# Attention's x turned by VectorE and four DMAs a batch instead of by TensorE

## The chip, the cores and the metric

The kernel runs on one core of a Trainium2 chip. The metric is device time in microseconds. Three runs of the kernel before took 1876.1 us in the median (1875.33 to 1876.7). TensorE is called PE here as in the profile, VectorE DVE, ScalarE ACT, GpSimd POOL, and SyncE SP; SP issues all DMAs.

## The reference

The kernel computes one block of 16 sequences (batches) of 512 tokens with 512 features, all in fp32: an attention of 16 heads with a gate, and a gated feed-forward part (FFN).

```
x = x + tanh(g_xattn) * attention(Q=layernorm(x), K=ctx, V=ctx)     # causal, 16 heads of 32
x = x + tanh(g_ffn)   * ffn(layernorm(x))
attention: q = Q @ Wq.T + bq;  k, v likewise from ctx;  softmax(q k.T * scale, causal) @ v;  @ Wo.T + bo
ffn: xr, xk = mixes of each token with the one before it
     sigmoid(xr @ W_r.T) * (square(relu(xk @ W_k.T)) @ W_v.T)
```

## The kernel before

Every fp32 product is made of three fp32r products of high and low parts (`exact_product`, L37 to 44): high by high, low by high, high by low (the three lines L41 to L43 of the profile). So each operand of a projection is first split: a high part is rounded to fp32r (a copy on ACT), and the low part is the original minus the high part.

The order of all work is written out by hand. Attention is cut into slots: slot i (0 to 258) handles head i of the 256 (16 batches of 16 heads); within batch b, s = i mod 16. In a slot PE makes the scores of head i (`scores`, three parts), the transposed probabilities of head i-3 (`probabilities`, three parts, LAG = 3), every fourth slot the values of four heads (`values`, for slots 0, 4, 8, 12 of a batch), and in between, by the table WORK, pieces of projections: of this batch (`q1 2` is chunk 2 of q's group 1), of the batch before (`o2- 01`) and of the batch after (`q0+ 01`). DVE finds the row minima of the negated scores (`maximum`, L1089, four a slot), ACT takes the exponentials (L692, three a slot), POOL masks the diagonal blocks (L484, L488) and adds the blocks up (L495, L498, L501), all of head i-3 in slot i. Each engine runs its own list in order; semaphores join them. On POOL, what a slot has besides its head stands ahead of the masks and sums of that slot.

For batch b+1 the layernorm statistics are taken in slots 3 and 4 of batch b, applied by ACT in slots 6 and 7 (`apply_layernorm`, L632). Then the normalised x has to be turned, so that features lie on partitions:

- PE turns it in 16 transposes of 128x128 (`transpose_x`, L1572, WORK's `x0+` to `x3+`, slots 10 and 11), 4 to each of four PSUM tiles.
- ACT copies each tile's high part to `xT[0]` (`high_part_x`, L646, slots 10 and 11).
- DVE forms the low part `xT[1]` from PSUM (`low_part_x`, L1067, slots 10 and 11).
- PE's first q projection of the next batch, `q0+ 01` in slot 12, waits for all four low parts (`project_q`, semaphore `xt_low`); the one before that uses them is `values` of slot 12.

In slot 12 POOL forms four low parts of the turned context (`low_part_c`, L553), for which `k0+` waits in slot 13. In slots 2 and 3 POOL adds the bias of the output projection to the four row blocks of the residual (`add_residual_bias`, L506), which lie in `x_io`; DVE's `add_output` (L1131) adds the projections to them in slots 6, 7, 10 and 12.

In the FFN the x of batches 3 to 15 is already turned by DVE and DMAs (`turn_x`, L1055, and `move_x`, L329): DVE transposes blocks of 32x32, reading rows of contiguous elements, and 16 DMAs put the blocks in place.

Of the kernel before, what the change touches and what calls it, by code (L numbers as in the profile page):

```python
# [7 lines left out]
ALU = mybir.AluOpType  # L8
# [5 lines left out]
P = 128  # L14
# [32 lines left out]
def gated_layer(nc, x, ctxT, mask, g_xattn, wqT, bq, wkT, bk, wvT, bv, woT, bo, g_ffn, ffn_wT, mu_k, mu_r, x1, mask_bias, out):  # L47
# [38 lines left out]
    with ExitStack() as ctx:  # L86
# [20 lines left out]
        tiles = sb("tiles", [P, T, D])  # L107
        x_io = sb("x_io", [P, T, D])
# [57 lines left out]
        x_loaded = sem("x_loaded")  # L166
        bn_done, ln_stats, ln_step, ln_applied = sem("bn_done"), sem("ln_stats"), sem("ln_step"), sem("ln_applied")
# [21 lines left out]
        res_loaded = sem("res_loaded")  # L189
# [73 lines left out]
        def bank_before(name, b):  # L263
            if b == 0 and name in FIRST:
                return FIRST[name]
            while True:
                name, back = BEFORE[name]
                b += back
                if 0 <= b < B:
                    return name, b  # L270
                if b < -2:
                    return None
# [11 lines left out]
        x_blocks = x_io[:].rearrange("p t d -> p (t d)").rearrange("p (n m c) -> p n m c", m=T, c=SIDE)  # L284
# [9 lines left out]
        def _(sp):  # L294
            def load_x(b):
# [6 lines left out]
                elif b == B + 2:  # L302
                    sp.wait_ge(xt_done, T * b)
                elif b == B + BY_DMA:
                    sp.wait_ge(o_done, T * B)
                elif b == B + BY_DMA + 1:
                    sp.wait_ge(xt_done, T * (b - 1))
# [4 lines left out]
                if b >= B + BY_DMA:  # L312
                    for a in range(QUARTERS):
                        here = x1[b - B, P * a:P * a + P].rearrange("(m c) d -> c m d", c=SIDE)
                        sp.dma_start(natural[b][SIDE * a:SIDE * a + SIDE], here).then_inc(x_mix_loaded[b % 2], 16)
                else:
                    here = (x[b] if b < B else x1[b - B]).rearrange("(t p) d -> p t d", p=P)
                    sp.dma_start(tiles[:] if b <= B else x_in[:], here).then_inc(x_loaded, 16)
# [12 lines left out]
            def load_c(b, k):  # L331
                sp.wait_ge(xt_done, T * b + k + 1)
# [37 lines left out]
            def load_residual(b):  # L370
                for m in range(T if b > 0 else 0):
                    sp.wait_ge(x1_stored[m], 16 * b)
                sp.dma_start(x_io[:], x[b].rearrange("(t p) d -> p t d", p=P)).then_inc(res_loaded, 16)

            def store_x1(b, m):
                sp.wait_ge(o_added, T * b + m + 1)
                sp.dma_start(x1[b, P * m:P * m + P], x_io[:, m, :]).then_inc(x1_stored[m], 16)
# [22 lines left out]
            def slot(i):  # L400
# [4 lines left out]
                if has_prev and s == 1:  # L405
                    load_residual(b - 1)
# [71 lines left out]
        def _(pool):  # L478
# [25 lines left out]
            def add_residual_bias(b, m):  # L504
                pool.wait_ge(res_loaded, 16 * (b + 1))
                nc.gpsimd.tensor_tensor(x_io[:, m, :], x_io[:, m, :], bo_gated[:], ALU.add).then_inc(res_ready, 1)  # L506
# [48 lines left out]

            def low_part_ffn(n, name, k):
# [9 lines left out]
            def slot(i):  # L566
                b, s = divmod(i, H)
                has_prev, has_next = 0 <= b - 1 < B, b >= 0 and b + 1 < B
                if s in (2, 3) and 0 <= b - 1 < B - 1:
                    add_residual_bias(b - 1, 2 * (s - 2))  # L570
# [1215 lines left out]
```

## Time and profile before

| | |
|---|---|
| median of 3 runs | 1876.1 us |
| the profiled execution, and the span in its trace | 1877.37 us, 1875.6 us |
| busy share of the span | PE 98%, DVE 73%, POOL 61%, ACT 57% |
| attention (256 slots) | to about 1335 us of the span |
| PE transposes of x, attention | 16 batches x 16, the first batch's ahead of the slots |
| mean granted clock | 0.996 |

Times in the trace are from the span's start. A row gives an engine's instruction with its start, its duration, its line of the kernel, what it writes and reads, and in brackets the idle time before it with what ended that. PE's matmuls overlap in their records, so the distance from one start to the next says how much of PE's time one takes. The batches of attention repeat every 81.2 us nearly to the hundredth, so one batch stands for all; the rows are of the batch whose slot 8 begins at 712.0 us (slot 9 at 717.4, slot 10 at 722.3, slot 11 at 727.7, slot 12 at 732.2).

### The profile page before, as it was taken

To read this page: it belongs to the slowest core of one execution; us is meant where nothing else is said; L and a number is where in the kernel's file an instruction comes from. 1 tells how busy PE (TensorE), PEld (TensorE's weight loads), DVE (VectorE), ACT (ScalarE), POOL (GpSimd) and SP (SyncE) were. 2 spreads that over 40 slices of the span, in tenths; PEclk is the share of its full clock that TensorE was granted. 3 is DMA by queue.
4 is the path that set the end of the run, shared out by engine and by line. 5 is a ranking of instruction groups with operands and counts; after the bars stand their busy time and mean duration, and the time that the engine had idled before them with its cause. 6 is when DMAs were issued, how large, how long until landed. Compare 5 with 4: busy or idle time off the path is not lost.

```text
span 1875.6 us, 35183 instructions
## 1 busy us (share of the span) xinstructions
PE 1843.8 (98%) x10928; PEld 1449.0 (77%) x10928; DVE 1372.9 (73%) x3732; ACT 1069.8 (57%) x2055; POOL 1142.2 (61%) x1833
## 2 busy tenths in 40 slices
PE   6999999999999999999999999999999999999999
PEld 5677777777777777777777777777678888888887
DVE  6776777677676777677677677767688787888864
ACT  5655555565555556555565555556575555656562
POOL 2777777777677777767777777776652423233231
PEclk9999999999999999999999999999999999999999
DMA  7555465445546545554645556465244535353421
GB/s 220 105 133 129 125 159 122 129 122 143 132 113 163 124 119 127 143 148 100 163 114 124 134 130 156 114 159 141 68 135 124 146 108 162 100 149 112 140 86 68
DMA packets 159801, 243.32 MB, mean 130 GB/s; under 512 B 22752, under 2 KB 51424, under 8 KB 158848
## 3 DMA queue, kind: packets, MB, share of 16 engines
q1 hardware_dynamic: 159616, 241.07, 49.7%
q8 instruction: 89, 1.46, 0.4%
q14 instruction: 96, 0.79, 0.2%
HBM read 92.06 MB, written 33.59 MB: 67 GB/s over the span
## 4 chain that ended last, share of the span: by engine, by line
PE 94%; DVE 3%; issue 1%; DMA 1%; POOL 0%; ACT 0%; SPq 0%; DVEq 0%; ACTq 0%
PE proj_ps L41 15%; PE proj_ps L42 15%; PE proj_ps L43 15%; PE score_ps L1446 10%; PE prob_ps L1470 8%; PE value_ps L1489 8%; PE score_ps L41 3%; PE score_ps L43 3%; PE score_ps L42 3%; PE sum_ps L1497 2%; PE sum_ps L43 1%; PE sum_ps L41 1%; PE sum_ps L42 1%; PE value_ps L41 1%; PE value_ps L43 1%; PE value_ps L42 1%
## 5 line engine op out<-in xcount | busy, mean ns | idle before, releaser
L1089 DVE CUSTOM_DVE_ANT_0 score_ps<-score_ps,causal 128x128 f32<-128x128 f32 (+3 forms) x1024 | 488.8, 505 | 291.5 <-PE score_ps L1446 291.4
L692 ACT ACTIVATE probs<-prob_ps 128x512 f32<-128x512 f32 (+1 forms) x768 | 396.1, 528 | 368.6 <-PE prob_ps L1470 184.6
L1446 PE MATMUL score_ps<-k_stack,q_stack 97*128 97x128 f32 (+3 forms) x1024 | 318.9, 353 | 4.5 <-DVE least L1089 3.6
L1470 PE MATMUL prob_ps<-q_stack,k_stack 100*128 100x512 f32 (+3 forms) x1024 | 280.5, 314 | 2.8 <-DMA q_stack<-max_rows 2.7
L563 POOL TENSOR_TENSOR kact<-square,kact 128x512 fp32r<-128x512 f32 x64 | 96.0, 1510 | 306.3 <-ACT kact L778 306.3
L495 POOL TENSOR_TENSOR prob_sum<-probs 128x384 f32<-128x384 f32 x256 | 260.0, 1016 | 0.0
L1446 PEld LDWEIGHTS score_ps<-k_stack,q_stack 97*128 97x128 f32 x1024 | 187.5, 189 | 75.1 <-issue 39.8
L498 POOL TENSOR_TENSOR prob_sum<-prob_sum,probs 128x256 f32<-128x256 f32 x256 | 198.2, 774 | 37.0 <-POOL prob_sum L495 0.4
L1470 PEld LDWEIGHTS prob_ps<-q_stack,k_stack 100*128 100x128 f32 x1024 | 192.0, 191 | 22.3 <-DMA q_stack<-max_rows 3.3
L484 POOL TENSOR_SCALAR_AFFINE_SELECT probs<-probs 128x256 f32<-128x256 f32 x256 | 104.7, 409 | 152.7 <-ACT probs L692 152.7
L488 POOL TENSOR_SCALAR_AFFINE_SELECT probs<-probs 128x256 f32<-128x256 f32 x256 | 106.8, 417 | 125.1 <-ACT probs L692 125.1
L1489 PE MATMUL value_ps<-probs,v 128*32 128x512 f32 (+3 forms) x2048 | 151.1, 436 | 0.0
L1089 DVE DVE_READ_ACCUMULATOR2_ANT least<- 128x1 f32 x1024 | 144.1, 141 | 0.0
L501 POOL TENSOR_TENSOR prob_sum<-prob_sum,probs 128x128 f32<-128x128 f32 x256 | 124.4, 486 | 20.1
L1489 PEld LDWEIGHTS value_ps<-probs,v 128*32 128x32 f32 x2048 | 60.2, 109 | 91.7 <-issue 80.3
L41 PE MATMUL proj_ps<-mix_k_high,ffn_wk_high 128*128 128x512 f32 x256 | 101.5, 396 | 2.1 <-DVE mix_k_low L1165 2.1
L41 PE MATMUL proj_ps<-wv_high,cT_high 128*128 128x512 f32 x256 | 101.6, 397 | 1.6 <-DVE staged L1072 1.6
L41 PE MATMUL proj_ps<-cT_high,wk_high 128*128 128x512 f32 x256 | 102.7, 401 | 0.4 <-DVE wk_low L1136 0.4
L41 PE MATMUL proj_ps<-xT_high,wq_high 128*128 128x512 f32 x256 | 101.8, 398 | 0.5 <-DVE wq_low L1136 0.5
L42 PE MATMUL proj_ps<-wv_low,cT_high 128*128 128x512 f32 x256 | 101.0, 395 | 0.0
L42 PE MATMUL proj_ps<-mix_k_low,ffn_wk_high 128*128 128x512 f32 x256 | 100.8, 394 | 0.0
L42 PE MATMUL proj_ps<-cT_low,wk_high 128*128 128x512 f32 x256 | 100.8, 394 | 0.0
(180 smaller groups left out, 4665.2 us busy)
## 6 DMA issues: line engine op xcount, KB each, us to landing
k_stack<-staged SPq DMA_DIRECT2D x384, 128.0 KB
q_stack<-staged SPq DMA_DIRECT2D x384, 128.0 KB, 3.1
x_io<-in_x SPq DMA_DIRECT2D x16, 1024.0 KB, 7.9
x<-x_io SPq DMA_DIRECT2D x64, 256.0 KB, 3.1
res<-x SPq DMA_DIRECT2D x64, 256.0 KB, 3.4
out_x<-res SPq DMA_DIRECT2D x64, 256.0 KB, 5.4
tiles<-in_x SPq DMA_DIRECT2D x15, 1024.0 KB, 5.4
tiles<-in_ctxT SPq DMA_DIRECT2D x60, 256.0 KB, 3.9
```

Source lines behind the costliest of these rows:

```text
L41: nc.tensor.matmul(out, s_high, m_high, start=first and n == steps[0], stop=False)
L42: nc.tensor.matmul(out, s_high, m_low, start=False, stop=False)
L43: done = nc.tensor.matmul(out, s_low, m_high, start=False, stop=last and n == steps[-1])
L488: nc.gpsimd.affine_select(out=pair, in_=pair, compare_op=ALU.is_ge, fill=0.0, base=0, pattern=[[0, 2], [1, P]], channel_multiplier=-1).the ...
L495: nc.gpsimd.tensor_tensor(total, here[:, P:S], here[:, PT_AT[1]:PT_AT[1] + LATE], ALU.add).then_inc(summed, 1)
L498: nc.gpsimd.tensor_tensor(total[:, P:LATE], total[:, P:LATE], here[:, PT_AT[2]:PT_AT[2] + 2 * P], ALU.add).then_inc(summed, 1)
L501: nc.gpsimd.tensor_tensor(total[:, 2 * P:LATE], total[:, 2 * P:LATE], here[:, PT_AT[3]:PT_AT[3] + P], ALU.add).then_inc(summed, 1)
L692: nc.scalar.activation(probs[:, u % RING, lo:hi], prob_ps[(3 * u + c) % 2][:, 0:hi - lo], ACT.Exp, scale=SCALE).then_inc(exp_done, 1)
L1089: nc.vector.tensor_tensor_reduce(out=here, in0=here, in1=causal[:, LATE - P * t:S], scale=-1.0, scalar=3e38, op0=ALU.add, op1=ALU.min, acc ...
L1446: last = nc.tensor.matmul(here[:, at:at + P * (t + 1)], q_stack[n][0:MASK_ROW + 1, j, P * t:P * t + P], k_stack[n][0:MASK_ROW + 1, j, 0:P ...
L1470: last = nc.tensor.matmul(here[:, at:at + width], k_stack[n][0:ROWS, j, P * k:P * k + P], q_stack[n][0:ROWS, j, P * k:S], start=True, stop ...
L1489: nc.tensor.matmul(value_ps[DH * j:DH * j + DH, P * k:S], v[:, value_block(b, g), k, at:at + DH], probs[:, (HG * G + j) % RING, PT_AT[k]:P ...
```

## The change

For batches 1 to 15 PE no longer turns x (batch 0's and the FFN's transposes on PE stay). Instead:

1. x is loaded by four DMAs, so that each quarter of 32 partitions holds 128 consecutive tokens, and it lies in a new tensor `turning`, beside which 128 more columns a token block are free.
2. In slot 8 of the batch before, DVE turns it by four block transposes (`turn_normalised`), each of 128x512 elements; features of one 32x32 block are read with a step of four elements. Each writes where the one before has read.
3. In slot 9 SP issues four DMAs (`move_normalised`), each of which takes 32 partitions of `turning` and puts them on 128 partitions of the room of `xT`'s low part, 256 KB each in rows of 2 KB. They wait for the turns and for the last q projection of this batch.
4. ACT copies the high parts from there (slots 10 and 11, as before), and POOL, which takes over from DVE, forms the low parts in place, two ahead of slot 11's masks and two ahead of slot 12's context parts.
5. PE reads `xT` in four pieces of 128 columns (`by_quarters`).
6. `x_io` has three row blocks instead of four; row block 2 takes block 0's place, is loaded in slot 8, and POOL adds its bias in slot 10 instead of slot 3 (but for the last batch, whose block 2 lies in `turning`). The context's loads wait for the four moves instead of PE's transposes.

```diff
+            def move_normalised(b):
+                sp.wait_ge(ln_turned, K * b)
+                sp.wait_ge(q_done, K * b)
+                for a in range(QUARTERS):
+                    sp.dma_start(quarter(x_room[1], a), turning[SIDE * a:SIDE * a + SIDE, :, 0:D]).then_inc(ln_moved[a], 16)
...
+                if has_prev and s == 8:
+                    load_residual(b - 1, 2)
+                if has_next and s == 9:
+                    move_normalised(b + 1)
...
+            def low_part_x(b, m):
+                pool.wait_ge(xt_high, T * b + m + 1)
+                nc.gpsimd.tensor_tensor(quarter(xT[1], m), quarter(x_room[1], m), quarter(xT[0], m).bitcast(F32), ALU.subtract
+                                        ).then_inc(xt_low, 1)
...
+                if s == 10 and 0 <= b - 1 < B - 1:
+                    add_residual_bias(b - 1, 2)
...
+                if has_next and s == 11:
+                    low_part_x(b + 1, 0)
+                    low_part_x(b + 1, 1)
                 if has_next and s == 12:
+                    low_part_x(b + 1, 2)
+                    low_part_x(b + 1, 3)
                     for k in range(K):
                         low_part_c(b + 1, k)
...
+                    act.wait_ge(ln_moved[m], 16 * b)
                     act.wait_ge(q_done, K * b)
+                    nc.scalar.copy(quarter(xT[0], m), quarter(x_room[1], m)).then_inc(xt_high, 1)
...
+            def turn_normalised(b, k):
+                dve.wait_ge(ln_applied, T * (b + 1))
+                wait(dve, ln_turned, K * (b - 1) + k)
+                nc.vector.transpose(out=turning[:, :, P * k:P * k + P].rearrange("p g (m c) -> p m g c", c=SIDE),
+                                    in_=tiles[:, :, P * k:P * k + P].rearrange("p m (c g) -> p m g c", c=SIDE)
+                                    ).then_inc(ln_turned, 1)
...
-                if has_next and s == 11:
-                    low_part_x(b + 1, 2)
+                if has_next and b >= 0 and s == 8:
+                    for k in range(K):
+                        turn_normalised(b + 1, k)
...
-                if g == 1 and b + 1 < B:
-                    pe.wait_ge(xt_low, T * (b + 2))
...
-                                     lambda k: [part[:, k, :] for part in xT], [k], k == 0, k == K - 1)
+                                     lambda k: [by_quarters(part, k) for part in xT], [k], k == 0, k == K - 1)
```

POOL from the last sum of slot 10 to the first mask of slot 12, before:

```order
L501 TENSOR_TENSOR prob_sum<-prob_sum,probs 128x128 [waits summed]
L484 AFFINE_SELECT probs<-probs 128x2x128 [waits exp_done]
L488 AFFINE_SELECT probs<-probs 128x256 [waits exp_done]
L495 TENSOR_TENSOR prob_sum<-probs 128x384 [waits masked]
L498 TENSOR_TENSOR prob_sum<-prob_sum,probs 128x256 [waits summed,masked]
L501 TENSOR_TENSOR prob_sum<-prob_sum,probs 128x128 [waits summed]
L553 TENSOR_TENSOR cT_low<-tiles,cT_high 128x512 [waits c_high] x4
L484 AFFINE_SELECT probs<-probs 128x2x128 [waits exp_done]
```

The same place with the change (`xT_room_low` is the room that the moves fill, `turning` holds the context by then):

```order
L543 TENSOR_TENSOR prob_sum<-prob_sum,probs 128x128 [waits summed]
L600 TENSOR_TENSOR xT_low<-xT_room_low,xT_high 128x512 [waits xt_high] x2
L526 AFFINE_SELECT probs<-probs 128x2x128 [waits exp_done]
L530 AFFINE_SELECT probs<-probs 128x256 [waits exp_done]
L537 TENSOR_TENSOR prob_sum<-probs 128x384 [waits masked]
L540 TENSOR_TENSOR prob_sum<-prob_sum,probs 128x256 [waits summed,masked]
L543 TENSOR_TENSOR prob_sum<-prob_sum,probs 128x128 [waits summed]
L600 TENSOR_TENSOR xT_low<-xT_room_low,xT_high 128x512 [waits xt_high] x2
L595 TENSOR_TENSOR cT_low<-turning,cT_high 128x512 [waits c_high] x4
L526 AFFINE_SELECT probs<-probs 128x2x128 [waits exp_done]
```

Two low parts stand ahead of slot 11's masks and sums, and two more behind these and ahead of the context's four.

DVE in slot 8 and at the start of slot 9 with the change (`ISA` with `score_ps` is one `maximum`, `ISA least` its accumulator read); without it the row of transposes is missing and nothing else:

```order
L1154 ISA score_ps,least<-score_ps,causal 128x256
L1154 ISA least 128x1
L1131 STREAM_TRANSPOSE turning<-turning 128x4x4x32 [waits ln_turned,ln_applied] x4
L1154 ISA score_ps,least<-score_ps,causal 128x384 [waits scores_done]
L1154 ISA least 128x1
L1154 ISA score_ps,least<-score_ps,causal 128x512 [waits scores_done]
L1154 ISA least 128x1
L1174 TENSOR_TENSOR sum_ps<-sum_ps,inverse 128x512 [waits inverted]
```

The four turns stand behind the second `maximum` of slot 8 and ahead of the third.

## Rows read from the trace of the kernel before

**Rows 1.** The page: busy time, share of the span and instructions of each engine.

```profile
PE 1843.8 (98%) x10928; PEld 1449.0 (77%) x10928; DVE 1372.9 (73%) x3732; ACT 1069.8 (57%) x2055; POOL 1142.2 (61%) x1833
```

**Rows 2.** Timeline of PE, slots 9 to 12: start, us, engine, line, what, count.

```profile
718.45 0.39 PE L43 MATMUL proj_ps<-xT_high,wq_low 128*128 128x512 f32 x1
...
721.47 0.28 PE L1470 MATMUL prob_ps<-q_stack,k_stack 100*128 100x256 f32 x1
...
722.75 0.60 PE L1572 MATMUL proj_ps<-ident,tiles 128*128 128x128 f32 x4
...
723.55 0.30 PE L1455 MATMUL sum_ps<-ident_parts,split_max 128*16 128x128 f32 x1
...
727.31 0.60 PE L1572 MATMUL proj_ps<-ident,tiles 128*128 128x128 f32 x4
727.66 0.48 PE L1446 MATMUL score_ps<-k_stack,q_stack 97*128 97x128 f32 x2
...
728.21 0.60 PE L1572 MATMUL value_ps<-ident,tiles 128*128 128x128 f32 x4
728.57 0.42 PE L1446 MATMUL score_ps<-k_stack,q_stack 97*128 97x384 f32 x1
...
736.81 0.39 PE L41 MATMUL proj_ps<-xT_high,wq_high 128*128 128x512 f32 x1
737.04 0.40 PE L42 MATMUL proj_ps<-xT_low,wq_high 128*128 128x512 f32 x1
```

**Rows 3.** Timeline of POOL, slots 4, 9, 10 and 12.

```profile
691.10 2.53 POOL L506 TENSOR_TENSOR x_io<-x_io,bo_gated 128x512 f32<-128x512 f32 x2
...
722.24 0.41 POOL L488 TENSOR_SCALAR_AFFINE_SELECT probs<-probs 128x256 f32<-128x256 f32 x1 [0.68 <-ACT probs L692]
...
724.58 0.46 POOL L501 TENSOR_TENSOR prob_sum<-prob_sum,probs 128x128 f32<-128x128 f32 x1
725.66 0.41 POOL L484 TENSOR_SCALAR_AFFINE_SELECT probs<-probs 128x256 f32<-128x256 f32 x1 [0.62 <-ACT probs L692]
...
734.34 2.97 POOL L553 TENSOR_TENSOR cT_low<-tiles,cT_high 128x512 fp32r<-128x512 f32 x2
738.36 2.60 POOL L553 TENSOR_TENSOR cT_low<-tiles,cT_high 128x512 fp32r<-128x512 f32 x2 [1.04 <-ACT cT_high L685]
```

**Rows 4.** Timeline of PE at 1.2 GHz: two matmuls of the FFN's k.

```profile
1322.22 0.63 PE L41 MATMUL proj_ps<-mix_k_high,ffn_wk_high 128*128 128x512 f32 x1
1322.64 0.63 PE L42 MATMUL proj_ps<-mix_k_low,ffn_wk_high 128*128 128x512 f32 x1
```

**Rows 5.** Timeline of PE: its three longest idle stretches after 20 us.

```profile
25.68 0.50 PE L41 MATMUL proj_ps<-wv_high,cT_high 128*128 128x512 f32 x1 [1.56 <-DVE staged L1072]
...
1308.69 0.51 PE L1470 MATMUL prob_ps<-q_stack,k_stack 100*128 100x512 f32 x1 [2.00 <-DMA q_stack<-max_rows]
...
1318.86 0.50 PE L41 MATMUL proj_ps<-mix_k_high,ffn_wk_high 128*128 128x512 f32 x1 [1.73 <-DVE mix_k_low L1165]
```

**Rows 6.** Busy time by stretch and, behind the engines, the granted clock.

```profile
1310.00:1316.00 6.00, 4.64 (x12) 3.19 (x11) 5.93 (x15) 3.16 (x6) 5.92 (x7) 0.50 0.01 3
1320.00:1323.00 3.00, 3.00 (x9) 2.49 (x8) 2.31 (x5) 2.52 (x6) 2.29 (x2) 0.50 0.01 3
20.00:28.00 8.00, 5.94 (x25) 4.29 (x24) 6.60 (x11) 7.15 (x15) 0.26 (x1) 1.00 0.38 91
```

**Rows 7.** Timeline of DVE, slot 8.

```profile
713.02 0.14 DVE L1089 DVE_READ_ACCUMULATOR2_ANT least<- 128x1 f32 x1
716.24 0.57 DVE L1089 CUSTOM_DVE_ANT_0 score_ps<-score_ps,causal 128x384 f32<-128x384 f32 x1 [3.07 <-PE score_ps L1446]
```

**Rows 8.** Line L1055, the FFN's block transposes: duration ns min/median/max.

```profile
L1055 DVE STREAM_TRANSPOSE x_io<-wo_room_high x28: 662/711/715, 1403.9 to 1798.2; 128x512 f32<-128x512 f32 x28
```

**Rows 9.** Timeline of PE: slot 9's first scores.

```profile
717.40 0.39 PE L1446 MATMUL score_ps<-k_stack,q_stack 97*128 97x128 f32 x2
```

**Rows 10.** The page's DMA issues: count, KB each, us from issue to landing.

```profile
x_io<-in_x SPq DMA_DIRECT2D x16, 1024.0 KB, 7.9
...
tiles<-in_ctxT SPq DMA_DIRECT2D x60, 256.0 KB, 3.9
```

More of the change, by code:

```diff
@@ L106, in gated_layer @@
         ident = sb("ident", [P, P])
-        tiles = sb("tiles", [P, T, D])
-        x_io = sb("x_io", [P, T, D])
+        turning = sb("turning", [P, T, P + D])
+        tiles = turning[:, :, P:P + D]
+        x_io = sb("x_io", [P, 3, D])
         staged, square = shared_room(nc, ctx, [P, 4, S], "staged", "square")
@@ L166, in gated_layer @@
         x_loaded = sem("x_loaded")
+        ln_turned, ln_moved = sem("ln_turned"), [sem(f"ln_moved{a}") for a in range(QUARTERS)]
         bn_done, ln_stats, ln_step, ln_applied = sem("bn_done"), sem("ln_stats"), sem("ln_step"), sem("ln_applied")
@@ L188, in gated_layer @@
         attn_high, attn_low = sem("attn_high"), sem("attn_low")
-        res_loaded = sem("res_loaded")
+        res_loaded = [sem(f"res_loaded{m}") for m in range(T)]
         res_ready, o_added = sem("res_ready"), sem("o_added")
@@ L268, in bank_before @@
                 b += back
-                if 0 <= b < B:
+                if 0 <= b < B and (name[0] != "x" or b == 0):
                     return name, b
@@ L331, in load_c @@
             def load_c(b, k):
-                sp.wait_ge(xt_done, T * b + k + 1)
+                for a in range(QUARTERS):
+                    sp.wait_ge(ln_moved[a], 16 * b)
                 sp.dma_start(tiles[:, k, :], ctxT[b, P * k:P * k + P]).then_inc(c_loaded[k], 16)
@@ L368, in stack_maxima, with load_residual @@
                              .rearrange("r j (t p) -> r (j t) p", p=P), max_rows[:]).then_inc(max_stacked[n][a], 16)
[L370 to L373, printed above, removed]
+            def load_residual(b, m):
+                if m == 2 and b < B - 1:
+                    sp.wait_ge(x1_stored[0], 16 * (b + 1))
+                elif m == 2:
+                    for n in range(QUARTERS):
+                        sp.wait_ge(ln_moved[n], 16 * (B - 1))
+                elif b > 0:
+                    sp.wait_ge(x1_stored[2 if m == 0 else m], 16 * b)
+                elif m < 2:
+                    sp.wait_ge(mask_stored, 16)
+                sp.dma_start(x_row(b, m), as_row(x[b, P * m:P * m + P], b, m)).then_inc(res_loaded[m], 16)
             def store_x1(b, m):
                 sp.wait_ge(o_added, T * b + m + 1)
-                sp.dma_start(x1[b, P * m:P * m + P], x_io[:, m, :]).then_inc(x1_stored[m], 16)
+                sp.dma_start(as_row(x1[b, P * m:P * m + P], b, m), x_row(b, m)).then_inc(x1_stored[m], 16)
             def load_ffn(name):
@@ L835, in third @@
                     copy_v(b + 1, s - 14)
-                if has_next and s == 10:
+                if has_next and b >= 0 and s == 10:
                     high_part_x(b + 1, 1)
@@ L861, in fourth @@
                     high_part_attn((i - VALUES) // HG)
-                if has_next and s == 10:
+                if has_next and b >= 0 and s == 10:
                     high_part_x(b + 1, 2)
@@ L1050, in turn_x @@
                 if j == BY_DMA:
-                    for n in range(T):
-                        dve.wait_ge(x1_stored[n], 16 * B)
+                    dve.wait_ge(o_done, T * B)
                 else:
@@ L1253, in fourth @@
                     correct((i - VALUES) // HG)
-                if has_next and s == 10:
-                    low_part_x(b + 1, 1)
                 if has_prev and s == 10:
```

80 lines of the change are left out of this document (48 added, 32 removed).

## The prediction

> **What bounds the kernel now.** I read the busy shares first: PE is busy for 1843.8 of the span's 1875.6 us and no other engine is above 73% [rows 1]. Then I read PE's timeline over slots 9 to 12 of one batch [rows 2]: matmul follows matmul without a bracket, so nothing is waited for, and whatever is taken off PE shortens the batch, as long as nobody makes PE wait in its place. So the question is not what the removed work costs but whether its new makers are in time. For that I read POOL's and DVE's timelines in the same slots [rows 3, 7], looking for the point up to which each is tied to PE and for its slack behind that point.
>
> The profiled execution took 1877.37 us, 1.8 more than its span and 1.3 more than the median of the three runs. I sum against 1877.4 and take 1.3 off at the end.
>
> **What is removed from PE.** The two transpose groups of slot 10 occupy PE from 722.75 to 723.55, those of slot 11 from 727.31 to 727.66 and from 728.21 to 728.57 [rows 2]: 0.80 + 0.35 + 0.36 = 1.51 us a batch. Fifteen batches lose them: 22.7 us, the most that the change can give.
>
> **What is added to DVE.** Four block transposes of 128x512 in slot 8. The FFN's take 0.71 us each [rows 8], so four take 2.84. In that slot DVE has finished its second minimum at 713.02 and waits 3.07 us for PE, which is making the values [rows 7]. Four fit with 0.2 us to spare, if the reading step of four elements costs nothing; the FFN's read contiguous rows, so no row here shows that step. From below they cost nothing; from above I take double, 1.42 each. Then they need 5.7 us, and the third minimum (716.24, ending at 716.81) comes 2.6 us late. PE's next scores, which need its PSUM bank, stand at 717.40 [rows 9], 0.6 us behind it: PE would wait 2.0 us a batch, 30 us in all. I take the nearest row, 0.71, thus nothing. The low parts that DVE loses in slots 10 and 11 give nothing back, since PE does not wait for DVE there.
>
> The Trainium skill's page "SBUF — State Buffer" (section "Door 1: The DMA port swizzle") says that SBUF is read in lines of 16 bytes and that each access which crosses to a new line pays. A step of four fp32 elements meets a new line at every element, so by that rule the turns run slower than the FFN's. Which of the two holds, no row of before shows; the rule's side is the doubled price above.
>
> **What is added to SP and the DMA queues.** Four moves of 256 KB a batch. They wait for the last q projection of the batch (its last step starts at 718.45 [rows 2]) and go out in slot 9 from about 718.9, ahead of the stacking of q, which waits for a low part formed later than that. Moves of 256 KB land in 3.9 us in the context's rows, and 1 MB in one issue in 7.9 us [rows 10]. So the quarters land between 722.8 and 726.8. ACT's high parts follow in slots 10 and 11, and POOL wants the first of them at 729.5 (below). I cost the moves at nothing; at the late end ACT, which stands in order, would delay slot 10's exponentials by about 1 us, and POOL with them: 15 us in all. The residual's third block and x's four loads go out slots ahead of use. Reading xT in four pieces of 128 columns changes no count of columns; I cost it at nothing.
>
> **What is added to POOL, the term that decides.** In slot 9 POOL's second mask waits for ACT's exponential of the probabilities that PE makes at 721.47, and starts at 722.24 [rows 2, 3]. From there POOL is tied to PE no more, it only works down its list, and at the end of it PE waits. The list of slots 9 to 12 up to the last low part:
>
> - Slot 9's rest: 722.24 to 725.04 (724.58 + 0.46), 2.80 us [rows 3].
> - The bias of row block 2, new in slot 10: 2.53 / 2, thus 1.26, to 726.30. Before, POOL waited here until 725.66 [rows 3].
> - Slot 10's masks and sums: 0.4 for the first mask and 2.80 as in slot 9, 3.2, to 729.5. ACT has slot 10's exponentials ready by then.
> - Two low parts: the context's, of the same size and kind, take 2.60 the two, or 2.97 the two where another engine's work lies beside them [rows 3]. To 732.1.
> - Slot 11's masks and sums, 3.2, to 735.3.
> - Two low parts, 2.60, to 737.9; with one lengthening of 0.4 on the way, 738.3. I take 738.1.
>
> PE reached its first q projection of the next batch at 736.81 [rows 2]; with 1.51 less in front of it it reaches it at 735.3. It needs all four low parts. So it stands still for 2.8 us a batch, and starts 1.3 us later than before: the 1.51 us are gone and 1.3 lost on top. Fifteen batches: +19.5 us (between +1.0 and +1.7 each, 15 to 26). Behind the stall I see nothing late next: the context's four low parts take POOL 5.2 us more, and until PE asks for the last of them it has the q pieces, slot 13's scores and three pieces of k to do; POOL falls in step with PE again where it waits for the exponentials after slot 0's values.
>
> **The clock after the stall.** In before's trace PE's idle stretches of 2.00 us and 1.73 us [rows 5] are followed by stretches at half the granted clock, 1310 to 1316 and 1320 to 1323 us, while after 1.56 us at 25.7 the clock stayed full [rows 6]: 2.4 GHz falls to 1.2. At half, the start of one matmul follows the last by 0.42 us, at full by 0.23 [rows 2, 4], so 3 us at half lose 1.4 us of work and 6 us lose 2.8. The new idle stretch of 2.8 us is longer than all three. Bounds: no fall at all, 0; a long fall each time, 42 us. I take a fall of some 3 us in two batches of three: 15 x 2/3 x 1.5 = +15 us. PE has the whole batch to do after the stall, so this is lost.
>
> **Sum.** 1877.4 + 19.5 + 15 = 1911.9, less 1.3: **1911 us**, slower by 35.
>
> **The rivals.**
>
> 1. *The stall without the clock.* The idle stretch costs only itself: 1877.4 + 19.5 - 1.3 = 1896 us. For it: one idle stretch of 1.56 us left the clock alone. Against: both longer ones did not.
> 2. *The turns read slowly.* DVE becomes late in slot 8, PE waits 2.0 us there, and POOL, tied to PE's slot 9, comes as much later, so the two waits add up: 1911 + 30 = 1941 us. Point from which it decides: above about 0.9 us a turn (3.07 + 0.6 over four). Late moves belong beside it: 1911 + 15 = 1926.
> 3. *Faster: POOL's low parts are in time.* This needs POOL's list to be 2.8 us shorter than I read it, in 15.9 us of work; PE then keeps the 22.7 us: 1877.4 - 22.7 - 1.3 = 1853 us. For it: the spans on POOL are called rough by the page, and DVE lies less beside POOL in slots 10 and 11 than before. Against: POOL's rows repeat to a few hundredths from batch to batch, and nothing shortens slots 9 to 11. Break-even is at 1.3 us less.
> 4. *No change,* if POOL's list is some 1.3 us shorter and the clock stays: 1876.
>
> **How the numbers follow.** The forecast with most of the clock's falls: 0.50. Rival 1: 0.18. Rival 2 with the late moves: 0.22. Rival 3: 0.07. Rival 4: 0.03. Rivals 1 and 2 and the forecast all come out slower, so slower has 0.90, faster 0.07. About 0.2% (3.8 us) is what a measurement of this kernel can tell from no change. The range goes from the stall's lower end without the clock (1876 + 15) to rival 2 (1941) with a little more: 1889 to 1945. It leaves out rivals 3 and 4 and the tail of rival 2.
>
> **What would show it.** Right: in the profile after, 15 idle stretches of PE of about 2.8 us ahead of the line L41 group with xT_high, released by POOL's line of xT_low; POOL without an idle bracket from slot 9's second mask to the context's parts; a batch of some 82.5 us where the clock stays and 84 where it falls; granted clock below 0.99 in the mean. The stream transposes on turning at 0.71 us and the third minimum of slot 8 still released by PE show DVE's step right; a row over 0.9 us and scores released by DVE show rival 2. Wrong altogether: a batch of 79.7 us and q projections that wait for nothing. It would also be wrong if the exponentials of slot 10 waited for the moves' landing, and POOL for ACT there.

## The result and the profile after

The changed kernel takes 1923.7 us (median of 5 runs, 1920.6 to 1925.9), where the kernel before takes 1876.7. The ratio is 1.0251 with a 95% interval of 1.0236 to 1.0265: slower by 47 us. The profiled execution took 1922.3 us, its span 1920.6, 45.0 more than before's span.

PE has lost its transposes and is busy for 3.7 us less than in [rows 1]; its idle time has grown by 48.7 us. POOL's busy time is up by 70.9 us, DVE's by 39.9.

```profile
PE 1840.1 (96%) x10688; PEld 1424.8 (74%) x10688; DVE 1412.8 (74%) x3732; ACT 1073.8 (56%) x2055; POOL 1213.1 (63%) x1893
```

Where PE stands still is read from the groups of the same page. Behind the second bar is the idle time just before the group, then what ended most of it.

```profile
L1506 PE MATMUL score_ps<-k_stack,q_stack 97*128 97x128 f32 (+3 forms) x1024 | 320.0, 354 | 19.5 <-DVE least L1154 18.4
L1530 PE MATMUL prob_ps<-q_stack,k_stack 100*128 100x512 f32 (+3 forms) x1024 | 282.3, 316 | 16.5 <-DMA q_stack<-max_rows 16.4
...
L41 PE MATMUL proj_ps<-xT_high,wq_high 128*128 128x512 f32 x256 | 103.6, 405 | 20.9 <-POOL xT_low L600 20.1
...
xT_room_low<-turning SPq DMA_DIRECT2D x60, 256.0 KB, 4.7
```

The last row is the new move, which lands in 4.7 us in the median. The same groups in the page of the kernel before:

```profile
L1446 PE MATMUL score_ps<-k_stack,q_stack 97*128 97x128 f32 (+3 forms) x1024 | 318.9, 353 | 4.5 <-DVE least L1089 3.6
L1470 PE MATMUL prob_ps<-q_stack,k_stack 100*128 100x512 f32 (+3 forms) x1024 | 280.5, 314 | 2.8 <-DMA q_stack<-max_rows 2.7
...
L41 PE MATMUL proj_ps<-xT_high,wq_high 128*128 128x512 f32 x256 | 101.8, 398 | 0.5 <-DVE wq_low L1136 0.5
```

So three waits have grown: for the minima on DVE, for the row maxima that a DMA brings, and for the low parts on POOL, which nothing waited for before (the 0.5 us there was for a weight's low part).

The period, from slot 8's first scores to those of the next batch, was 81.2 us. It is now 83.5 to 84.0 in ten of fourteen periods and 84.3 to 86.4 in the other four. I follow one batch (slot 8 starts at 736.81). First PE: the rows with a bracket, slot 9's last probabilities (747.30, which answer to 721.47 in [rows 2]) and those of slot 10 (751.49); the last row answers to 736.81 there.

```profile
743.27 0.50 PE L1506 MATMUL score_ps<-k_stack,q_stack 97*128 97x128 f32 x2 [0.90 <-DVE least L1154]
...
747.30 0.28 PE L1530 MATMUL prob_ps<-q_stack,k_stack 100*128 100x256 f32 x1
...
751.49 0.28 PE L1530 MATMUL prob_ps<-q_stack,k_stack 100*128 100x256 f32 x1
...
753.90 0.50 PE L1530 MATMUL prob_ps<-q_stack,k_stack 100*128 100x512 f32 x1 [0.52 <-DMA q_stack<-max_rows]
...
764.03 0.47 PE L41 MATMUL proj_ps<-xT_high,wq_high 128*128 128x512 f32 x1 [1.44 <-POOL xT_low L600]
```

The rows of [rows 2, 9] that answer to these have no bracket. Two stretches tell the loss: from slot 8's start to slot 9's last probabilities 10.49 us against 9.48 before (+1.0), and from there to the first q projection 16.73 against 15.34 (+1.39, 721.47 to 736.81 in [rows 2]). Together 2.4 us a batch, 36 in fifteen.

The first of the two is DVE's. Its timeline in slot 8 answers to [rows 7].

```profile
737.84 0.14 DVE L1154 DVE_READ_ACCUMULATOR2_ANT least<- 128x1 f32 x1
737.84 4.87 DVE L1131 STREAM_TRANSPOSE turning<-turning 128x512 f32<-128x512 f32 x4
742.62 0.54 DVE L1154 CUSTOM_DVE_ANT_0 score_ps<-score_ps,causal 128x384 f32<-128x384 f32 x1
743.07 0.14 DVE L1154 DVE_READ_ACCUMULATOR2_ANT least<- 128x1 f32 x1
```

Four turns take 4.87 us where the wait had 3.07. The third minimum has no bracket any more: it is late, and PE's next scores with it. By line, the turns take 1.14 us in the median, the FFN's in [rows 8] 0.71.

```profile
L1131 DVE STREAM_TRANSPOSE turning<-turning x60: 1096/1138/1171, 64.2 to 1246.4; 128x512 f32<-128x512 f32 x60
```

The second stretch is POOL's. This is the list of the prediction, from slot 9's second mask to the end of the low parts; it answers to [rows 3].

```profile
748.07 0.41 POOL L530 TENSOR_SCALAR_AFFINE_SELECT probs<-probs 128x256 f32<-128x256 f32 x1 [1.16 <-ACT probs L750]
...
750.83 1.29 POOL L548 TENSOR_TENSOR x_io<-x_io,bo_gated 128x512 f32<-128x512 f32 x1
752.06 0.41 POOL L526 TENSOR_SCALAR_AFFINE_SELECT probs<-probs 128x256 f32<-128x256 f32 x1
752.42 0.41 POOL L530 TENSOR_SCALAR_AFFINE_SELECT probs<-probs 128x256 f32<-128x256 f32 x1
...
755.18 2.54 POOL L600 TENSOR_TENSOR xT_low<-xT_room_low,xT_high 128x512 fp32r<-128x512 f32 x2
...
759.61 1.27 POOL L540 TENSOR_TENSOR prob_sum<-prob_sum,probs 128x256 f32<-128x256 f32 x1
760.96 0.46 POOL L543 TENSOR_TENSOR prob_sum<-prob_sum,probs 128x128 f32<-128x128 f32 x1
761.37 2.52 POOL L600 TENSOR_TENSOR xT_low<-xT_room_low,xT_high 128x512 fp32r<-128x512 f32 x2
763.84 5.06 POOL L595 TENSOR_TENSOR cT_low<-turning,cT_high 128x512 fp32r<-128x512 f32 x4
```

No bracket stands behind 748.07; the context's low parts begin 15.77 us later. The prediction had 15.9. SP shows the order in which the transfers go out: the four moves, q's stacking, and only then the row maxima that PE waits for at 753.90.

```profile
744.78 4.20 SPq L345 DMA_DIRECT2D xT_room_low<-turning  x4
749.08 2.33 SPq L370 DMA_DIRECT2D q_stack<-staged  x3
751.50 0.67 SPq L395 DMA_DIRECT2D q_stack<-max_rows  x1
752.21 1.83 SPq L379 DMA_DIRECT2D k_stack<-staged  x3
754.21 1.93 SPq L361 DMA_DIRECT2D turning<-in_ctxT  x4
```

Issuing the four moves takes SP 4.20 us, while the four loads of the context, also of 256 KB each, take 1.93. So the row maxima go out 4.20 us behind slot 9's last probabilities (747.30). Before it was 2.70 us behind 721.47:

```profile
724.17 0.65 SPq L367 DMA_DIRECT2D q_stack<-max_rows  x1
```

### The profile page after: what moved, and what is told of

It reads as the page before. It is cut to its first block, busy times and chain, and to the rows that moved or that the text cites. A ratio compares the mean times of both kernels' runs of the same rounds, so it can differ in the third digit from the quotient of the medians.

```text
span 1920.6 us, 35003 instructions
## 1 busy us (share of the span) xinstructions
PE 1840.1 (96%) x10688; PEld 1424.8 (74%) x10688; DVE 1412.8 (74%) x3732; ACT 1073.8 (56%) x2055; POOL 1213.1 (63%) x1893
## 3 DMA queue, kind: packets, MB, share of 16 engines
q8 instruction: 87, 1.43, 0.3%
## 4 chain that ended last, share of the span: by engine, by line
PE 75%; DVE 8%; POOL 6%; SPq 5%; DMA 3%; issue 2%; ACT 1%; DVEq 0%; ACTq 0%; POOLq 0%
PE proj_ps L41 13%; PE proj_ps L42 13%; PE proj_ps L43 13%; PE score_ps L1506 8%; PE prob_ps L1530 6%; PE value_ps L1547 4%; DVE turning L1131 3%; PE score_ps L41 3%; PE score_ps L42 3%; PE score_ps L43 3%; POOL xT_low L600 2%; SPq L345 2%; DMA turning<-in_ctxT 2%; PE sum_ps L42 1%; PE sum_ps L43 1%
## 5 line engine op out<-in xcount | busy, mean ns | idle before, releaser
L1506 PE MATMUL score_ps<-k_stack,q_stack 97*128 97x128 f32 (+3 forms) x1024 | 320.0, 354 | 19.5 <-DVE least L1154 18.4
L1530 PE MATMUL prob_ps<-q_stack,k_stack 100*128 100x512 f32 (+3 forms) x1024 | 282.3, 316 | 16.5 <-DMA q_stack<-max_rows 16.4
L41 PE MATMUL proj_ps<-xT_high,wq_high 128*128 128x512 f32 x256 | 103.6, 405 | 20.9 <-POOL xT_low L600 20.1
L42 PE MATMUL proj_ps<-xT_low,wq_high 128*128 128x512 f32 x256 | 101.5, 396 | 0.0
L41 PE MATMUL proj_ps<-wo_high,attn_high 128*128 128x512 f32 x248 | 100.0, 403 | 1.5
```

Of the source, the lines that this page charges most:

```text
L41: nc.tensor.matmul(out, s_high, m_high, start=first and n == steps[0], stop=False)
L42: nc.tensor.matmul(out, s_high, m_low, start=False, stop=False)
L1506: last = nc.tensor.matmul(here[:, at:at + P * (t + 1)], q_stack[n][0:MASK_ROW + 1, j, P * t:P * t + P], k_stack[n][0:MASK_ROW + 1, j, 0:P ...
L1530: last = nc.tensor.matmul(here[:, at:at + width], k_stack[n][0:ROWS, j, P * k:P * k + P], q_stack[n][0:ROWS, j, P * k:S], start=True, stop ...
```

## The experiments

Theory A: two waits in series set the loss, DVE's turns that read with a step (+1.0 us a batch) and POOL's list (+1.4). Its rivals: one of them is a shadow of the other, so that mending one gives nothing; or the moves on SP are to blame. The edits are shown against the changed kernel where nothing else is said, and cut to the lines that matter (`...`). Ratios are to the kernel before, run again beside each (1877.6 to 1878.4 us); their intervals reach 2 to 5 us to either side.

**The bias addition back in slot 9**

```diff
-                if s == 10 and 0 <= b - 1 < B - 1:
+                if s == 9 and 0 <= b - 1 < B - 1:
                     add_residual_bias(b - 1, 2)
```

> The changed kernel with one line moved: POOL adds the bias of row block 2 ahead of slot 9's masks, where POOL waits 1.66 us for ACT in two pieces, instead of slot 10's. Theory (POOL's list from slot 9's second mask to the fourth low part of x decides when q of the next batch starts): the list is 1.26 us shorter, PE's wait ahead of that q falls from 1.44 us to about 0.2, 15 batches give 19 us: 1905 us. Rival (the four moves land late and hold ACT's high parts, and POOL only follows): POOL has the same last low part, no change, 1923.

Measured: 1924.0 us (1922.2 to 1931.3), ratio 1.0252 (1.0232 to 1.0273). A miss. POOL's timeline in slots 9 and 10 of one batch shows why.

```profile
752.29 1.29 POOL L548 TENSOR_TENSOR x_io<-x_io,bo_gated 128x512 f32<-128x512 f32 x1
...
758.59 0.41 POOL L530 TENSOR_SCALAR_AFFINE_SELECT probs<-probs 128x256 f32<-128x256 f32 x1 [1.02 <-ACT probs L750]
```

With 1.29 us less on its list in slot 10, POOL waits 1.02 us for slot 10's exponentials. ACT's timeline of the changed kernel had it already, in its third exponential of slot 10:

```profile
751.80 0.38 ACT L750 ACTIVATE probs<-prob_ps 128x256 f32<-128x256 f32 x1 [0.54 <-PE prob_ps L1530]
```

It starts 0.31 us behind PE's probabilities at 751.49 and ends at 752.18; POOL's second mask stood at 752.42. So the list was only 0.24 us behind there: shortened by more than that, the path to q begins at slot 10's probabilities instead of slot 9's. The time is the rival's, but not for its reason: ACT waits for PE here, not for a move.

**All four low parts in slot 11**

```diff
                 if has_next and s == 11:
-                    low_part_x(b + 1, 0)
-                    low_part_x(b + 1, 1)
+                    for m in range(T):
+                        low_part_x(b + 1, m)
                 if has_next and s == 12:
-                    low_part_x(b + 1, 2)
-                    low_part_x(b + 1, 3)
```

> The changed kernel with all four low parts of x ahead of slot 11's masks and sums on POOL. Theory: the fourth is done 3.2 us earlier, PE's wait of 1.44 us a batch goes wholly, and nothing else becomes late, since slot 11's sums are not wanted before slot 0: 24 us less, about 1899 us; the waits for DVE in slot 8 (0.9 us a batch) stay. Rival (moves and ACT's high parts decide): the third and fourth high part come too late for POOL, it stands idle there, and less than 10 us are won.

Measured: 1905.4 us (1900.6 to 1908.2), 1.0151 (1.0134 to 1.0168). The page's row of the first q projections has no wait for POOL left.

```profile
L41 PE MATMUL proj_ps<-xT_high,wq_high 128*128 128x512 f32 x256 | 101.3, 396 | 0.9 <-DVE wq_low L1199 0.9
```

The period is 82.2 to 82.5 in half of the batches and up to 83.9 in the others, the stretch from slot 8 to slot 9's last probabilities still 10.48 in most. The POOL wait was real and worth 18.3 us, of the 24 expected.

**The turns read without a step.** DVE reads rows of 32 neighbouring elements; the channels then come out in another order, Wq's rows are stored in that order, and batch 0's x is written in it by its normalisation (not shown).

```diff
-    in_=tiles[:, :, P * k:P * k + P].rearrange("p m (c g) -> p m g c", c=SIDE)
+    in_=tiles[:, :, P * k:P * k + P].rearrange("p m (g c) -> p m g c", c=SIDE)
...
-    "wqT": tiles(heads_by_pairs(a["L0_xattn_Wq"])),
+    "wqT": interleaved(tiles(heads_by_pairs(a["L0_xattn_Wq"]))),
```

> The changed kernel with turns that read 32 features next to each other instead of with a step of four; Wq's rows are laid out in the order that this gives, and batch 0's x is written in that order by its normalisation. Theory (the step costs): a turn takes 0.71 us instead of 1.11 to 1.17, DVE's third minimum of slot 8 is in time, PE's wait of 0.9 us there goes, 15 batches give 16 us: 1908 us; POOL's list is as long as before, so PE, which comes earlier, waits longer ahead of q, 2 us or more, and if idle stretches of that length pull the clock down, up to 15 us of it come back. Rival (the turns are long because each waits for the one before, or because of the four-dimensional pattern): 1.1 us a turn as before and 1923.

Measured: 1909.6 us (1907.8 to 1912.0), 1.0169 (1.0154 to 1.0185). By line:

```profile
L1131 DVE STREAM_TRANSPOSE turning<-turning x60: 704/711/714, 64.8 to 1230.9; 128x512 f32<-128x512 f32 x60
```

The same block transposes take 0.71 us, and the stretch to slot 9's last probabilities is back at 9.48. The wait for the low parts stays (17.8 us). The step was worth 14.2 us. The order in which the read pattern nests its dimensions changes together with the step; the two were not tried apart.

**Both**

> Both edits: plain turns, and all four low parts of x ahead of slot 11's masks. Theory: the two waits stand one behind the other and add up, so both gains do: 1924 - 16 - 24 = 1884 us, and less if the rare falls of the clock go too; what is then left of PE's waits is the one for the DMA of the maxima in slot 11 (0.5 us a batch, more when PE comes earlier), which the long issue of the moves on SP makes late. If the waits were one and the same, the two together would give no more than the larger alone, 1899.

Measured: 1887.1 us (1884.7 to 1887.6), 1.0046 (1.0031 to 1.0061). 18.3 and 14.2 add up to 32.5; together they gave 36.6, the same within the intervals. The waits are in series and theory A stands. But with both gone the period is 81.2 to 81.5 in nine of fourteen and up to 82.6 in the others, not the 79.7 that 81.2 less the 1.51 of the transposes would be. The third wait of the page is the largest now:

```profile
L1530 PE MATMUL prob_ps<-q_stack,k_stack 100*128 100x512 f32 (+3 forms) x1024 | 282.7, 317 | 16.2 <-DMA q_stack<-max_rows 16.0
```

**The row maxima ahead of q's stacking**, alone:

```diff
+                if has_next and s == 10:
+                    stack_q(i + 2)
-                if i % HG == 1 and 0 <= i + 3 < N:
+                if i % HG == 1 and 0 <= i + 3 < N and not (has_next and s == 9):
                     stack_q(i + 3)
```

> The changed kernel with the SP queue of slots 9 and 10 reordered: the stacking of q behind the four moves is put behind the maxima's row of slot 10, so that this small DMA goes out some 2.3 us earlier. Theory (PE's wait of 0.5 us for the maxima in slot 11 lies ahead of POOL's last low part, which holds PE anyway): the wait for the maxima goes, the wait ahead of q grows by as much, no change, 1923 us (1918 to 1926). Rival (SP's queue is the bound of the batch: the chain of waits has 5% of SP): 10 us less or more, 1913.

Measured: 1928.0 us (1922.9 to 1934.0), 1.0269 (1.0246 to 1.0293). That is 2 us above the theory's range, and its interval overlaps that of the changed kernel. The wait for the maxima shrinks from 16.5 to 4.6 us, that ahead of q grows from 20.9 to 23.7 and that of the scores from 19.5 to 26.5: nothing is won while POOL's list stands behind it.

**The low parts on DVE again**, the turns and moves as in the changed kernel; POOL's low parts are taken out and these stand in slots 10 and 11 (not shown):

```diff
+            def low_part_moved(b, m):
+                dve.wait_ge(xt_high, T * b + m + 1)
+                nc.vector.tensor_tensor(quarter(xT[1], m), quarter(x_room[1], m), quarter(xT[0], m).bitcast(F32), ALU.subtract
+                                        ).then_inc(xt_low, 1)
```

> The changed kernel with the low parts of x formed by VectorE again, from the moved x in SBUF, in the places of slots 10 and 11 where the kernel before has them; POOL is out of it. Theory: like all four low parts ahead of slot 11's masks, the wait ahead of q goes wholly (about 20 us, 1905 us), and the turns' 0.9 us in slot 8 stay; DVE, which comes out of slot 8 late, adds some 0.7 us a low part in slots 10 and 11, which can cost PE a few tenths of a us a batch: 1903 to 1912. Rival (moves and high parts hold PE): no change.

Measured: 1901.1 us (1898.4 to 1908.0), 1.0130 (1.0109 to 1.0151), 2 us below the theory's range. It is no dearer on the whole than POOL with a better place (1905.4): a low part takes 0.83 us there in the median, 1.29 on POOL.

**Both repairs and the maxima first**

> Plain turns, all four low parts ahead of slot 11's masks, and the maxima's row ahead of the stacking of q on SP. With POOL and the turns out of the way PE's wait for the maxima in slot 11 (16.2 us in all in the run without this edit) is the largest left. Theory: it goes, less a little that other waits take: 1887 - 12 = 1875 us, level with the kernel before. Rival (the landing of the moved and loaded data holds ACT and with it PE, and the wait for the maxima only shows it first): 1885.

Measured: 1885.6 us (1881.0 to 1888.5), 1.0035 (1.0019 to 1.0051). A miss: the wait for the maxima falls to 6.8 us, but the scores' idle time rises from 4.8 to 14.1. DVE's timeline and then PE's, at the change from slot 10 to 11:

```profile
733.20 0.75 DVE L1196 SCALAR_TENSOR_TENSOR x_io<-proj_ps,gate,x_io 128x512 f32<-128x512 f32 x1 [2.07 <-PE proj_ps L43]
733.86 0.29 DVE L1154 CUSTOM_DVE_ANT_0 score_ps<-score_ps,causal 128x128 f32<-128x128 f32 x1
```

```profile
733.00 0.40 PE L1508 MATMUL score_ps<-k_stack,q_stack 97*128 97x128 f32 x2
...
734.65 0.50 PE L1508 MATMUL score_ps<-k_stack,q_stack 97*128 97x512 f32 x1 [0.61 <-DVE least L1154]
```

DVE's last work of slot 10 is the addition of the output o2, and it waits 2.07 us for PE to make o2. Slot 11's minima stand behind it, and PE waits for them. From the end of o2 (733.00) to these scores PE takes 1.65 us, 0.61 of them the wait. In the kernel before it took 1.76 us, from 727.31 [rows 2] to

```profile
729.07 0.44 PE L1446 MATMUL score_ps<-k_stack,q_stack 97*128 97x512 f32 x1
```

and 0.71 of them were PE's own transposes of slot 11. The removed work had covered a wait.

**The same, with o2 made in one piece later in slot 10**

```diff
-            10: ("x0+,x1+", "o2- 01", "o2- 23,x2+"),
+            10: ("x0+,x1+", "", "o2- 0123,x2+"),
```

> The same with one entry of WORK changed: in slot 10 the whole projection o2 stands behind the last probabilities instead of half ahead of them. Theory: the transposes that were taken out of slot 10 had given DVE the time to free o2's bank; without them PE comes to o2 about 0.4 us too early and waits; with o2 behind the probabilities this wait goes too: 1875 - 6 = 1869 us, faster than the kernel before. Rival (DVE's output addition of slot 10, which waits for o2, and the scores behind it then come late): 1875 or more.

Measured: 1887.1 us (1884.3 to 1887.9), 1.0047 (1.0032 to 1.0062). A miss: the scores of slot 11 still wait 0.61 us in most batches, for DVE is still bound to o2.

Theory B, from these two: what keeps the period at 81.2 is the addition of o2 in slot 10. Rival: DVE and POOL are full there, and every order makes PE wait somewhere.

**The addition of o2 in slot 11, o2 in another bank than o3**, on top of both repairs and the maxima first (the bank's cases for the first batch and the last two are not shown):

```diff
-                if has_prev and s == 10:
+                if has_prev and s == 11:
                     add_output(b - 1, 2)
-                "q3": 0, "k3": 1, "x0": 0, "x1": 2, "x2": 0, "x3": 2, "o2": 1, "o3": 1}
+                "q3": 0, "k3": 1, "x0": 0, "x1": 2, "x2": 0, "x3": 2, "o2": 0, "o3": 1}
-        BEFORE = {"q0": ("x2", 0), "v0": ("q0", 0), "q1": ("v0", 0), "v2": ("q1", 0), "q2": ("v2", 0), "o0": ("q2", 1),
+        BEFORE = {"q0": ("o2", -2), "v0": ("q0", 0), "q1": ("v0", 0), "v2": ("q1", 0), "q2": ("v2", 0), "o0": ("q2", 1),
-                  "k3": ("o1", -1), "o2": ("k3", 1), "o3": ("o2", 0)}
+                  "k3": ("o1", -1), "o2": ("q3", 1), "o3": ("k3", 1)}
```

> This is the version of turn_plain_low_11_maxima_first with one more move: VectorE adds attention's o2 to the residual in slot 11 instead of slot 10, and o2 stands in bank 0 while o3 keeps bank 1, so that o3 need not wait for that addition. Theory (the removed PE transposes had covered VectorE's wait of 2.07 us for o2, and that wait sets the first scores of slot 11): the score wait of 0.61 us a batch goes and with it most of 13.9 us of idle in front of the scores; the period falls from 81.2 to 81.3 us to 80.3 to 80.6, and the time from 1885.6 to 1870 to 1876, level with the kernel before or a little under it. Rival (VectorE's list in slots 8 to 12 is full, and any order of it makes TensorE wait somewhere): the wait turns up in front of another TensorE instruction of slots 11 to 13, the period stays at 81.2, the time at 1884 to 1887.

Measured: 1889.9 us (1886.8 to 1892.6), 1.0062 (1.0049 to 1.0075). Theory B fails, and the rival fits, though the time is 3 us above its range too. The wait for the minima is smaller (scores 9.9 us in all) and the first q projection comes 0.4 to 0.8 us earlier in most batches (14.4 to 14.8 us behind slot 9's last probabilities, 15.2 without the edit). But the period is 81.2 to 81.4 in most, as it was: PE's next keys now wait for POOL.

```profile
L41 PE MATMUL proj_ps<-cT_high,wk_high 128*128 128x512 f32 x256 | 104.6, 409 | 3.8 <-POOL cT_low L601 2.8 <-DVE wk_low L1205 0.6
```

POOL, with four low parts in slot 11, goes on to the context's four:

```profile
1138.34 1.29 POOL L554 TENSOR_TENSOR x_io<-x_io,bo_gated 128x512 f32<-128x512 f32 x1
...
1142.70 5.01 POOL L606 TENSOR_TENSOR xT_low<-xT_room_low,xT_high 128x512 fp32r<-128x512 f32 x4
...
1151.24 2.56 POOL L601 TENSOR_TENSOR cT_low<-turning,cT_high 128x512 fp32r<-128x512 f32 x2
```

The last row ends with its view, at 1153; the four take 5.06 us. The idle time of 2.8 us in all understates what is lost there. Read by starts, PE is 0.92 us ahead of turn_plain_low_11_maxima_first up to slot 13's last probabilities (29.35 against 30.27 us behind slot 8, in the batches that start at 1125.33 and 1125.62), and 0.01 behind it in the second piece of k after that (31.36 against 31.35).

**The same with the maxima behind q's stacking**, as the changed kernel has them.

> The same without the move of the queries' stacking, so that the row maxima are sent behind it, as in turn_plain_low_all_in_11 (1887.1 us). Theory: the wait of 16.2 us in all in front of the probabilities for the row maxima stays and is what ends last, 1886 to 1888. Rival (the wait for the row maxima is only where VectorE's late minima show): it shrinks with the addition moved, and the time falls under 1880.

Measured: 1891.2 us (1890.8 to 1893.4), 1.0072 (1.0058 to 1.0086), the same as its neighbour within the intervals. The wait for the maxima is 22.3 us in all, against 16.2 in turn_plain_low_all_in_11: it stayed. The time is 3 us over the theory's range.

**The bias addition in slot 9, on top of output_add_in_11**; the edit is that of the first experiment.

> output_add_in_11 with GpSimd's addition of the bias to residual 2 in slot 9 instead of slot 10. In output_add_in_11 the queries of the next batch start 0.8 us earlier than in turn_plain_low_11_maxima_first, and the period stays 81.2 to 81.3 all the same, because the first keys then wait for GpSimd's low parts of the context; GpSimd is busy without a gap from the bias addition (1.29 us) on. Theory (GpSimd's list ends last there): its list starts about 0.5 us earlier, bounded by ScalarE's exponentials of slot 10, the period falls to 80.7 to 80.9 and the time from 1889.9 to 1881 to 1884. Rival (another thing sets 81.2): no change, 1888 to 1892.

Measured: 1884.4 us (1881.5 to 1887.0), 1.0034 (1.0021 to 1.0046). The sign is the theory's, and the time 0.4 us above its range: 5.5 us less (the two intervals just miss each other), and 80.85 to 80.87 in five of fifteen periods. The others are 81.1 to 82.2.

**One low part on DVE as well**, the edit against the run just told:

```diff
-                    for m in range(T):
+                    for m in range(T - 1):
                         low_part_x(b + 1, m)
+                if 0 <= b < B - 1 and s == 10:
+                    low_part_moved(b + 1, 3)
```

> The same, and the fourth low part of the turned x formed by VectorE at the end of slot 10, where the addition of o2 stood and VectorE then had 1.09 us of idle time; GpSimd forms the other three. Theory (GpSimd's list ends last): 0.5 us for the bias and 1.25 us for the fourth low part are more than the keys' wait of about 1 us, so the wait goes, the period falls to 80.2 to 80.5 us and the time to 1874 to 1879, level with the kernel before. Rival (another thing sets 81.2): no change, 1888 to 1892. Rival (VectorE has no room left): a wait for its minima in slot 11 takes the place of the keys' wait, 1883 to 1888.

Measured: 1927.7 us (1920.7 to 1929.8), 1.0260 (1.0242 to 1.0277). A miss by 50 us, and of my own making. DVE at the end of slot 10:

```profile
1170.82 0.75 DVE L1134 TENSOR_TENSOR xT_low<-xT_room_low,xT_high 128x512 fp32r<-128x512 f32 x1 [3.35 <-ACT xT_high L709]
```

DVE waits 3.35 us for ACT's fourth high part, which in ACT's order stands behind slot 11's first exponential, and slot 11's minima are queued behind DVE's wait. The idle time that I had read as the end of slot 10 lay in slot 11. The scores' idle time is 43.9 us in all, so this run says nothing on whether POOL's relief would pay.

## Why the prediction was right, and where not

The sign, the place and POOL's list were right. The time came out 12.7 us above the forecast, inside the range. In the profiled execution the loss is 45.0 us where the forecast summed 34.5. The 10.5 between are +15 for the turns (rival 2 at half its price), +1.4 for POOL's list, -10 for a clock term that was too large, and some 4 that are not explained. So that the number came this near is in part luck: the clock's excess hides two thirds of what the turns cost. Point by point:

- *PE loses 1.51 us a batch.* Right as a removal: the instructions are gone. But between slot 9's last probabilities and the first q PE loses 1.46 ahead of the stall (16.73 against the 15.34 - 1.51 that were left to do, less the stall's 1.44): 0.52 for the row maxima, 0.33 ahead of o2 (750.00, 0.61 behind the scores' start where before had 0.28), the rest in smaller pieces. I had seen only the stall at the end and put 2.8 us there in one piece. It is 1.44.
- *POOL's list, 15.9 us and a q that starts 1.3 us later.* Right in its size: 15.77 and 1.39, thus 20.9 us in fifteen batches against 19.5. One step in it was too strong. I wrote that ACT had slot 10's exponentials ready, so that the bias addition of 1.26 us stood on the path. It was ready by 0.24 us only, and bias_in_9 gained nothing for that reason.
- *DVE's four turns hide in a wait of 3.07 us.* This is the step that failed, and it is a size: I took 0.71 us from [rows 8] and bounded it by 1.42. It measured 1.14 in the median. That is over the 0.9 from which rival 2 decides: +1.0 us a batch, 15 us in all, where rival 2 had 30 by the double price. turn_plain shows it to be the read pattern: same instruction, same tiles, same place, 0.71. The Trainium skill's page "SBUF — State Buffer" (section "Door 1: The DMA port swizzle") speaks for that direction, since a step of four fp32 elements reaches a new line of 16 bytes at each element. The trace agrees that it costs, at 1.6 times rather than double. The same section of the Trainium skill adds: "So how far you can stride for free depends on dtype: 4 fp32, 8 bf16, 16 int8." If that is taken to make a step of four fp32 elements free, turn_plain contradicts it. The row that I followed was for contiguous reads and did not bear on the step.
- *The moves cost nothing.* They land in 4.7 us, and the first high part starts at 749.66, ahead of POOL's want. But they hold SP for 4.20 us, which makes the row maxima late. In the changed kernel this lies beside POOL's list (maxima_first gave nothing); with that repaired it is the largest wait (16.2 us). Once a landing did hold ACT: in the batch that starts at 566.5 the context's four loads, not the moves, take 3.90 us to issue, and ACT waits 2.61 for the first of them.

```profile
584.13 3.90 SPq L361 DMA_DIRECT2D turning<-in_ctxT  x4
...
588.36 0.62 ACT L743 CAST cT_high<-turning 128x512 fp32r<-128x512 f32 x1 [2.61 <-DMA turning<-in_ctxT]
```


- *The clock, +15.* Too much. Stretches at 1.2 GHz add up to 23.9 us up to 1367 us, against 13.7 in before; 10.2 us at half lose 5.1 of work. Behind the stall for the low parts the clock fell in two batches of fifteen, not in ten; one longer fall, from 80.2 to 87.0, followed a wait of 2.81 us for the row maxima. The profiled execution had the highest mean clock of the five (0.994, the others 0.989 to 0.993), so in the others the clock may have cost more; the slowest of them took 3.6 us more. In the trace of bias_in_9, with stalls of the same kind (1.43 us in most), it fell behind six of them.

By these terms: 21 + 15 + 5 = 41 us of the 45.0 measured. The longest period, 86.4, is that of the batch with the late loads and a fall of the clock; where else the remaining 4 lie was not taken apart.

Where the gain of 22.7 us went is answered in part. With the two waits repaired the kernel is still 0.3 to 0.7% slower than before (ratios 1.0034 to 1.0072, each interval above 1), and no order tried is faster. PE's transposes had stood in slots 10 and 11, where DVE waits for o2, the row maxima travel and POOL prepares two operands. Take them away and PE comes to these points earlier, but the others don't: output_add_in_11 shows the same 0.8 us go from one wait to the next, the minima's to the keys'. Whether an order exists that keeps a part of the 1.51 us in every batch stays open; the periods of 80.85 in the last but one run say that 0.4 can be had in some. Why its other batches are longer was not settled.

## What to carry to other kernels

When work leaves an engine that is busy all the time, list what the other engines do under it: each wait of theirs that it covered (here o2's addition, the row maxima, four low parts) ends at the same time as before, and PE loses there what it has won. Take the price of an operation from a row with the same access pattern, not only with the same size. A list on another engine is tied again at each of its waits, and slack of a quarter of a microsecond looks like none in the sum but decides what mending it is worth.

## What the runs showed of the hardware

- A 128x512 fp32 block transpose on DVE took 1.10 to 1.17 us with a step of four elements on the read, 0.70 to 0.71 without.
- Issuing four moves of 256 KB from 32 partitions to 128 took SP 4.2 us, four loads of 256 KB 1.9 to 2.3, and 3.9 in one batch of fifteen; in the kernel before these four took 2.0 to 3.2.
- POOL's addition over 128x256 took 0.73 us in the slot before and 1.27 at 759.61 in the changed kernel.
- The clock after idle stretches: it stayed at 2.4 GHz (1.00) after 1.87 us at 258.99 and after 1.44 at 764.03; it fell to 1.2 (0.50) after 2.35 at 594.98, but also after 1.43 at 1100.13. In these rows the length of the single stretch does not tell it.

PE's timeline at three of these stalls (the fourth stands above), and behind it the windows around or behind the four, in which the granted clock is the third number from the end.

```profile
258.99 0.47 PE L41 MATMUL proj_ps<-xT_high,wq_high 128*128 128x512 f32 x1 [1.87 <-POOL xT_low L600]
...
594.98 0.47 PE L41 MATMUL proj_ps<-xT_high,wq_high 128*128 128x512 f32 x1 [2.35 <-POOL xT_low L600]
...
1100.13 0.47 PE L41 MATMUL proj_ps<-xT_high,wq_high 128*128 128x512 f32 x1 [1.43 <-POOL xT_low L600]
```

```profile
256.00:262.00 6.00, 4.13 (x23) 3.23 (x20) 2.99 (x10) 3.85 (x8) 6.00 (x6) 1.00 0.52 149
764.00:770.00 6.00, 5.97 (x29) 5.07 (x30) 4.12 (x11) 3.10 (x7) 6.00 (x7) 1.00 0.08 28
...
595.60:599.00 3.40, 3.40 (x11) 2.77 (x10) 0.99 (x5) 1.42 (x3) 3.40 (x4) 0.50 0.01 2
1100.80:1104.20 3.40, 3.40 (x12) 2.73 (x11) 1.52 (x6) 1.45 (x3) 3.40 (x4) 0.50 0.04 13
```
